# Tail of a fused attention and ternary-FFN kernel: y of the last three tiles stays on chip, and GpSimd adds the residual of the last tile but one

## The diff under test

y of tiles 5, 6 and 7 is neither stored to the scratch tensor nor loaded back: it is read from its slot of `abuf`. VectorE no longer adds y to tile 6, so the fourth block of tile 7 follows the third at once; GpSimd adds y to tile 6 in four blocks and then issues the store. The negation of tile 7's y on ScalarE moves from between the squares of its third and fourth block to the slot of tile 4.

```diff
--- before.py
+++ after.py
@@ -41,6 +41,7 @@
 LEAD = 1
 FFN0 = 1 + NT - LEAD
 SLOTS = FFN0 + NT
+SPILLED = NT - 3
 NBANK = 8
 HS = 1024
 ATT_STRIPS = 27
@@ -366,6 +367,7 @@
     f_bias = sem("t_f_bias")
     f_normed = sem("t_f_normed")
     out_made = sem("t_out_made")
+    summed_g = sem("t_summed_g")
     out_done = [sem(f"t_out_done{i}") for i in range(3)]
     v_own = Count(nc, "v_own")
     s_own = Count(nc, "s_own")
@@ -383,7 +385,7 @@
         return fbuf[:, (t_ % 3) * D:(t_ % 3 + 1) * D]
 
     def yt(t_):
-        return ybuf[:, (t_ % 2) * D:(t_ % 2 + 1) * D]
+        return ybuf[:, (t_ % 2) * D:(t_ % 2 + 1) * D] if t_ < SPILLED else at(t_)
 
     def bank(i):
         return mbanks[i % NBANK][:]
@@ -442,10 +444,10 @@
             load_y(1)
             turn(6)
             turn(7)
-            for t_ in range(2, NT):
+            for t_ in range(2, SPILLED):
                 load_y(t_)
             for ng in range(4):
-                q.wait_ge(out_made, NT + ng)
+                q.wait_ge(out_made, NT - 1 + ng)
                 q.dma_start(out=block(out_hbm[OWN - 128:OWN, :], ng), in_=block(ft(NT - 1), ng)).then_inc(last_out, 16)
             q.wait_ge(last_out, 64)
 
@@ -543,15 +545,22 @@
                 j = s_ - 1
                 if job(j):
                     g_.wait_ge(y_made, j + 1)
-                    if j:
-                        g_.wait_ge(y_out, 16 * j)
-                    g_.dma_start(out=y_hbm[128 * j:128 * j + 128, :], in_=at(j)).then_inc(y_out, 16)
+                    if j < SPILLED:
+                        if j:
+                            g_.wait_ge(y_out, 16 * j)
+                        g_.dma_start(out=y_hbm[128 * j:128 * j + 128, :], in_=at(j)).then_inc(y_out, 16)
                     if j + 1 < NT:
                         g_.dma_start(out=xre[:], in_=x_hbm[HALO + 128 * (j + 1):HALO + 128 * (j + 2), :]
                                      ).then_inc(xre_in, 16)
                 u = s_ - FFN0 - 1
+                if u == NT - 2:
+                    g_.wait_ge(f_normed, NT - 1)
+                    for ng in range(4):
+                        g_.tensor_add(block(ft(u), ng), block(ft(u), ng), block(yt(u), ng)).then_inc(summed_g, 1)
+                    g_.wait_ge(summed_g, 4)
                 if 0 <= u < NT - 1:
-                    g_.wait_ge(out_made, u + 1)
+                    if u < NT - 2:
+                        g_.wait_ge(out_made, u + 1)
                     g_.dma_start(out=out_hbm[128 * u:128 * u + 128, :], in_=ft(u)).then_inc(out_done[u % 3], 16)
             for i in range(3):
                 g_.wait_ge(out_done[i], 16 * len(range(i, NT - 1, 3)))
@@ -923,13 +932,12 @@
                     rstd(sc(u, 14), sc(u, 14), u + 1, f_var, epsv).then_inc(f_rstd, 1)
                     s.wait_ge(f_bias, u + 1)
                     s.activation(ft(u), ft(u), AF.Identity, bias=sc(u, 15), scale=sc(u, 14)).then_inc(f_normed, 1)
+                if u == NT // 2:
+                    s.wait_ge(xn_made, NT)
+                    s.activation(yt(NT - 1), yt(NT - 1), AF.Identity, bias=sc(NT - 1, 8), scale=-1.0).then_inc(last_y, 1)
                 if u == NT - 2:
                     s.wait_ge(f_sq, NT - 1)
                     for ng in range(4):
-                        if ng == 3:
-                            s.wait_ge(y_in[(NT - 1) % 2], 16 * ((NT - 1) // 2 + 1))
-                            s.activation(yt(NT - 1), yt(NT - 1), AF.Identity, bias=sc(NT - 1, 8), scale=-1.0
-                                         ).then_inc(last_y, 1)
                         s.wait_ge(last_made, ng + 1)
                         s.activation(block(junk, ng), block(ft(NT - 1), ng), AF.Square,
                                      accum_out=fin[:, 4 + ng:5 + ng]).then_inc(last_sq, 1)
@@ -1198,8 +1206,9 @@
                 if job(j):
                     v.wait_ge(y_made, j + 1)
                     stats_of(sc(j, 9), sc(j, 10), sc(j, 11), sc(j, 12), y_sq, j + 1, y_var)
-                if job(p):
-                    v.wait_ge(y_in[p % 2], 16 * (p // 2 + 1))
+                if job(p) and p < NT - 2:
+                    if p < SPILLED:
+                        v.wait_ge(y_in[p % 2], 16 * (p // 2 + 1))
                     v.wait_ge(f_normed, p + 1)
                     v.tensor_add(ft(p), ft(p), yt(p)).then_inc(out_made, 1)
                 take(3)
```

## The program it belongs to

```
x = x + layernorm(attention(layernorm(x)))      # 32 heads, window of +-8 tokens, width 2048
x = x + layernorm(ffn(layernorm(x)))            # called y below: the x that enters this line
ffn(h) = (layernorm(h) @ sign(W).T) * max|W| * gamma + beta
```

## Baseline

| | |
|---|---|
| time, median of 3 | 663.6 us (663.52 to 663.73) |
| profiled execution: span of the slowest core (core 1) | 661.5 us |
| spans of the other cores | 658.1 to 660.2 us |
| busy: PE, DVE, ACT, POOL | 94%, 62%, 51%, 37% of the span |
| last matmul ends (core 1) | 646.08 us |
| VectorE's last piece of the chain of waits ends | 656.5 us |

### Profiler output for the unedited kernel

How to read it: one execution, slowest core, us unless ns; L and a number is a source line. 1 busy time by engine, 2 the same in 40 slices (tenths; PEclk the granted TensorE clock), 3 DMA queues, 4 the chain that set the end, 5 groups by cost and what they waited for, 6 DMA issues and landing times.

```text
span 661.5 us, 12799 instructions; the slowest of 8 cores (658.1 to 661.5 us)
## 1 busy us (share of the span) xinstructions
PE 621.4 (94%) x3664; PEld 330.6 (50%) x3664; DVE 412.8 (62%) x798; ACT 340.2 (51%) x1016; POOL 244.2 (37%) x394
## 2 busy tenths in 40 slices
PE   0799999999999999999999999899999999999990
PEld 0544444445666666666666666444444444444440
DVE  5975100203667777777777777532888884776766
ACT  3352000101778888888888888812544341424344
POOL 6112132122766777766676776700010010000000
PEclk9999999999999999999999999999999999999996
DMA  7999959920346666565566663795768869547465
GB/s 218 266 242 228 159 90 154 169 49 1 65 96 122 118 121 125 127 128 129 128 128 123 123 125 82 128 162 167 212 191 240 202 191 355 126 127 221 161 174 207
DMA packets 35028, 102.24 MB, mean 155 GB/s; under 512 B 18946, under 2 KB 18946, under 8 KB 28674
## 3 DMA queue, kind: packets, MB, share of 16 engines
q0 software_dynamic: 10944, 67.11, 45.2%
q1 hardware_dynamic: 24018, 34.31, 20.8%
HBM read 114.00 MB, written 16.78 MB: 198 GB/s over the span
## 4 chain that ended last, share of the span: by engine, by line
PE 81%; DMA 10%; DVE 3%; issue 2%; ACT 2%; POOL 0%; DVEq 0%; ACTq 0%; POOLq 0%
PE bank L631 33%; PE bank L700 26%; PE bank L592 14%; DMA xbuf<-x_shard 5%; DMA Wp<-proj_wt 5%; PE bank L647 2%; PE bank L655 2%; PE bank L668 2%; ACT junk L919 1%; DVE bnst L963 1%; ACT fbuf L925 1%; PE bank L608 1%; DVE fbuf L1103 1%; PE bank L656 0%; DVE fbuf L1204 0%
## 5 line engine op out<-in xcount | busy, mean ns | idle before, releaser
L631 PE MATMUL bank<-lnT,wbf 128*128 128x512 bf16 (+2 forms) x1280 | 248.4, 338 | 0.0
L631 PEld LDWEIGHTS bank<-lnT,wbf 128*128 128x128 bf16 x1280 | 122.8, 98 | 83.6
L893 ACT ACTIVATE tstrip<-tstrip,soft 128x144 f32<-128x144 f32 x256 | 103.0, 403 | 37.4 <-DVE soft L1083 36.5
L478 POOL TENSOR_TENSOR tstrip<-tstrip,maskb 128x288 f32<-128x288 f32 x128 | 93.3, 730 | 75.0 <-DVE tstrip L1006 74.8
L700 PE MATMUL bank<-Wp,attnT 128*128 128x512 bf16 x512 | 112.9, 379 | 1.5 <-DMA Wp<-proj_wt 1.0
L592 PE MATMUL bank<-vwbf,lnT 128*128 128x512 bf16 x512 | 112.9, 381 | 0.0
L700 PE MATMUL bank<-Wf,attnT 128*128 128x512 fp8e4 x512 | 110.7, 379 | 0.0
L1006 DVE TENSOR_TENSOR tstrip<-bank,maskm 128x288 f32<-128x288 f32 x128 | 58.1, 454 | 49.5 <-PE bank L647 48.0
L700 PEld LDWEIGHTS bank<-Wf,attnT 128*128 128x128 bf16 x512 | 50.1, 98 | 60.4
L700 PEld LDWEIGHTS bank<-Wp,attnT 128*128 128x128 bf16 x512 | 49.6, 98 | 60.5 <-issue 2.4
L592 PEld LDWEIGHTS bank<-vwbf,lnT 128*128 128x128 bf16 x512 | 49.9, 98 | 59.4 <-issue 1.4
(11 more groups left out here) (109 smaller groups left out, 683.8 us busy)
## 6 DMA issues: line engine op xcount, KB each, us to landing
fwstage<-ffn_wt SPq DMA_DIRECT2D x32, 512.0 KB, 6.5
wbf<-qk_strips POOLq DMA_DIRECT2D x32, 512.0 KB, 6.7
xbuf<-x_shard POOLq DMA_DIRECT2D x8, 1024.0 KB, 17.6
Wp<-proj_wt POOLq DMA_DIRECT2D x4, 2048.0 KB, 33.7
xre<-x_shard POOLq DMA_DIRECT2D x8, 1024.0 KB, 8.1
y_scratch<-abuf POOLq DMA_DIRECT2D x8, 1024.0 KB, 5.0
ybuf<-y_scratch SPq DMA_DIRECT2D x8, 1024.0 KB, 8.3
out<-fbuf POOLq DMA_DIRECT2D x7, 1024.0 KB, 10.1
```

Source lines behind the costliest of these rows:

```text
L478: g_.tensor_add(ts3(g)[:, 2 * i:2 * i + 2, :], ts3(g)[:, 2 * i:2 * i + 2, :], window(maskb, g, i)).then_inc(biased, 1)
L631: last = t.matmul(qkbanks[gg % 3][:, 0:wd], wslot(2 * ph + is_k)[:, kc * 128:(kc + 1) * 128], lnT[:, kc * TOK + c0:kc * TOK + c0 + wd], st ...
L893: last = s.activation(ts3(m)[:, u, :], ts3(m)[:, u, :], AF.Exp, bias=neg_max(m)[:, u:u + 1], accum_out=total(m)[:, u:u + 1])
```

## On the chip

About level: a run takes 0.3% less time than it did.

The kernel with the change takes 661.58 us (median of 9), against 663.6 us before: a ratio of 0.997, 95% interval 0.996 to 0.998. One of the nine executions took 782.57 us, in a slower state in which the cores of one die were granted a TensorE clock of 0.82 to 0.83 against 0.99; executions in that state count in the medians of this document and not in its ratios.

The account below looks back on a forecast made before the run. The prediction took a serial tail to bound the kernel where the change acts: 2.2 us won, nearly all lost to shared DMA engines, 0.3 us left, so 663.3 us against 663.6 before, range 662.2 to 664.4.

Parts of the forecast that it names:

- The step that failed: In the fifteen stages before the tail, y transfers run beside a busy TensorE; their removal was given no price.
- The prediction's gain: Tail: moving VectorE's addition of y to tile 6 to GpSimd takes 2.20 us off the path to the last four stores.
- The prediction's case for faster: Tail: tile 6's store sends most bytes before tile 7's start; up to 1.8 us kept, near 661.8 us; chance 0.25.
- The prediction's price: Tail: four GpSimd additions at 1.04 us or more need 4.2 to 5.2 us; tile 6's store leaves one to two microseconds later.
- The case for slower: Tail: VectorE holds GpSimd up, four additions take about 10 us, tile 6's store lands last; 665.5 us, chance 0.09.
- The prediction's loss: Last stores: 2.1 MB starting together near 653 needs about 5.3 us of DMA; nearly all of the 2.2 us is lost.
- the prediction's sum for this case: Tail: of the 2.2 us won, nearly all is lost to the shared DMA engines; 0.3 us remains.

Follow-up runs that it names:

- the repeat: The whole change run again beside the other experiments on one chip, against the kernel before: 661.94 us, ratio 0.9966.
- the swap alone: Kernel with the change, but y of tiles 5 and 6 stored and reloaded again; GpSimd still adds y to tile 6: 667.72 us, ratio 1.0054.

## Review

### Why the prediction was wrong

**Main cause of the measured gain.** The kernel became 2.0 us faster because the stores of y no longer stand ahead of tile 7's residual load (the x that is added to its attention result) in GpSimd's DMA queue. On the slowest core of each that load took 17.8 us to land before and 12.8 us after, VectorE started on tile 7's y at 549.2 to 556.5 us of the span instead of 558.1 to 561.4, and it reached the last matmul without a backlog. Moving that one load ahead of one store in the kernel before, with every y transfer kept and no other edit, gave 661.24 us against 663.62. Keeping y on chip with VectorE's addition left in place gave 660.59 us.

**The step that failed: the y transfers run beside the matmuls, so their removal has no price.** TensorE indeed lost nothing to them: from 536 us to its last matmul it waits for nothing on any core, before or after. But VectorE did: it waited 4.4 to 9.8 us for the residual load on every core, 100 us before the end. The trace of before showed that the debt was still open at the end. Between 561.5 us and the end no wait of VectorE is one for TensorE, on any core: it always had a finished block in front of it. Two additions of beta, one tile apart, on core 1, and TensorE's matmuls of the FFN, all eight tiles:

```profile
627.59 2.29 DVE L1208 SCALAR_TENSOR_TENSOR fbuf<-fbuf,bet 128x2048 f32<-128x2048 f32 x1
...
638.91 2.29 DVE L1208 SCALAR_TENSOR_TENSOR fbuf<-fbuf,bet 128x2048 f32<-128x2048 f32 x1
```

```profile
L700 PE MATMUL bank<-Wf,attnT 128*128 128x512 fp8e4 x512 | 110.7, 379 | 0.0
```

VectorE took 11.3 us for a tile, while TensorE took 110.7 / 8 = 13.8 us. An engine that is faster than the one that feeds it and still has a backlog is catching up, and gains 2.5 us per tile; 5 us sooner at the start is enough to wipe out a lag of 2 to 3.8 us at the end. The prediction took the backlog as a fixed property of the tail and never asked where it came from.

**The prediction's gain: the 2.20 us addition lies on the path to the last stores.** True of the kernel before, but only because VectorE was late. Once it is on time, the addition fits into its wait for TensorE: with the addition kept on VectorE, the fourth block is multiplied 0.27 us after the last matmul on seven cores of eight, against 0.10 us without it. The prediction's case for faster, 661.8 us at a chance of 0.25, comes near the measured time by luck: it kept a gain from this addition, which is worth nothing here.

**The prediction's price: four additions on GpSimd take 4.2 to 5.2 us.** They took 5.4 us, and 5.7 us where VectorE was busy beside them. The price of 1.04 us for 512 columns came from an operation with a smaller second input and a bf16 output; in the kernel with the change, on its slowest core, three blocks took 1.25 to 1.27 us and the one begun while VectorE was adding beta 1.71 us. The case for slower, 665.5 us without a sum for it, feared that VectorE would stretch these additions to 10 us; what was held up more was VectorE. The Trainium skill, GPSIMD Engine Reference, section "Elementwise — side-by-side cycle accounting", gives 4.5 us for one fp32 addition of 2048 columns; these runs have no addition of that size, and show 1.37 us in the mean for each of four blocks of 512.

**The prediction's loss: both stores want the DMA engines at once, and nearly all of the 2.2 us goes.** The stores do meet if VectorE stays late, but the loss is larger. With only the swap and GpSimd's additions in place and y of tiles 5 and 6 through memory, the kernel took 667.72 us, 4.1 us more than before, where the prediction's sum for this case gives 0.3 us less. The prediction sized the collision from bytes alone and left out that GpSimd's additions slow VectorE's operations, 2.3 us on the final chain of the slowest core; the rest lies behind that chain, where the span ends 8.35 us after it instead of 4.97, and was not taken apart further. In the kernel with the whole change, the same additions start 3.4 to 4.4 us before the last matmul (2.4 on the slowest core of the repeat), and tile 6's store leaves at 1.5 to 2.5 us after it, 3.3 us ahead of tile 7's first (3.9 us after it and 2.3 us ahead on that core of the repeat).

**What the second half of the change is worth.** Nothing, or less. Without the swap and GpSimd's additions the kernel took 660.59 us, with them 661.94 on the same chip. The intervals of the two ratios overlap (0.9936 to 0.9969 and 0.9952 to 0.998), but of the nine times behind the second (660.89 to 663.07 us) only one lies below the longest of the six behind the first (659.87 to 661.10). The traces agree: the span ends 11.5 to 11.8 us after the last matmul without, and 12.1 to 15.0 us with them on the same chip.

Two things differ between them, the slowing of VectorE's chain beside GpSimd and the later store of tile 6, and no run kept one without the other. On most cores the chain isn't slowed at all: it ends 6.8 us after the last matmul with them and 6.9 us without, and the span still ends 12.1 to 12.6 us after it with them against 11.5 to 11.7 us without. There the later store is the only one of the two left.

### What to carry to other kernels

Before you price a move in a tail, ask whether the engine that bounds it is behind its producer, and since when: a backlog on an engine that is faster than its feeder is a debt from an earlier wait, and paying it there makes the work on the tail's path free. A transfer taken away is worth what stood behind it in its queue, even if no wait names the transfer itself; here exchanging two issues was enough. Work given to GpSimd beside a serial VectorE chain is to be priced with what it does to that chain.

### What the runs showed of the hardware

- A 1 MB load issued right behind a 1 MB store on GpSimd's queue landed after 17.8 us, and after 12.8 us when issued ahead of it, with the same transfers around it; the DMA share in the kernel before was 0.95 to 1.06 from 545 to 560 us. The Trainium skill, DMA: Bandwidth & Descriptors, section "Queues, rings and completion order", says that a DMA engine consumes the descriptors of a ring in order (in its paragraph on the queues of SyncE and ScalarE) and takes turns between the rings that have work; the trace agrees on GpSimd's queue. An estimate from this case: if the 310 to 406 GB/s of the kernel before at 545 to 555 us are shared evenly between GpSimd's queue and SyncE's, one more megabyte takes 5.2 to 6.8 us.
- VectorE operations with two inputs in SBUF slow down beside a GpSimd addition: the addition of beta to 512 columns from 0.69 to 0.98, 1.16 and 1.64 us, a one-column operation with two inputs from 0.16 to 0.77 us. The multiplication of a PSUM bank by gamma stayed at 0.69 us beside it, and a one-column operation with one input at 0.15 us. The Trainium skill, SBUF — State Buffer, section "Who interferes with whom", says that VectorE's second SBUF input goes through an interface that it shares with GpSimd's reads, and that operations with one SBUF input outside the two-port modes are spared; the trace agrees on both. The operation that subtracts the mean has one wide input and still went from 0.88 to 1.65 us for two; that section counts `tensor_scalar` among those that can enter a two-port mode.
- Issued while the store of tile 6 was under way, tile 7's 256 KB stores took 4.1 us to land (median, on the slowest core with the swap alone; 3.8 to 4.8 on the eight cores), against 2.6 us in the kernel before (2.6 to 2.8).
